# Gated linear attention loop: norms in one step, states in order, keys turned by DMA transposes

### Which function is being tuned?

```python
q = l2norm(x @ Wq)          # per head, 8 heads of 128
k = l2norm(x @ Wk)
v = x @ Wv
alpha = sigmoid(x @ Wg)     # a gate for each key column
# for each token t, S is 128 x 128 per head
S = alpha_t[:, None] * S + k_t[:, None] * v_t[None, :]
o_t = S.T @ q_t
...
x = layernorm(x + o @ Wo)
x = layernorm(x + bitlinear(gelu(bitlinear(x, w1, b1)), w2, b2))
```

### Which lines change?

The keys are turned by a DMA transpose on SyncE's queue into one of two buffers; the transposes on TensorE and the copy on ScalarE go. The loads of weight pieces are issued one step later in that queue. The query norm of a unit and the key norm of the next are formed together, in one PSUM bank of their own (no longer in the bank of the gates), with one clamp on VectorE and one logarithm and exponential on ScalarE. The states have four slots per unit in two sets; a block's scaling now follows its addition, and the key decay of the next unit stands between blocks 1 and 2. The output product starts all four blocks before it waits for the first state.

```diff
+            def turn_keys(u):                       # SyncE
+                n = unit(u)[3]
+                sp.wait_ge(key_dec, u + 1)
+                if u >= 2:
+                    sp.wait_ge(kv_mm, u - 1)
+                sp.dma_start_transpose(out=KT[u % 2][:, 0:n].rearrange("p (c n) -> p c n", n=128), in_=KD[:, 0:n]
+                                       ).then_inc(key_tt[u % 2], 16)
...
-            for u in range(-2, NU):
-                if u >= 1 and has_q(u - 1):
+            for u in range(-2, NU + 1):
+                if 0 <= u < NU:
+                    turn_keys(u)
+                if 1 <= u < NU and has_q(u - 1):
                     store_o(u - 1)
-                for _ in range(len(mean_pieces(u)) + len(tern_pieces(u))):
+                for _ in range(len(mean_pieces(u - 1)) + len(tern_pieces(u - 1)) if u > -2 else 0):
...
             def scale_v(u):                         # GpSimd
-                pool.wait_ge(key_rk, u + 1)
+                pool.wait_ge(nrm_r, u + 1)
...
             for u in range(-2, NU):
+                    scale_v(u + 1)
                     if has_q(u + 1):
                         low_part(u + 1)
-                    scale_v(u + 1)
...
             def gate(u):                            # TensorE
-                if u >= 2:
-                    pe.wait_ge(key_ncl, u - 1)
...
-            def turn_keys(u):
-                pe.wait_ge(key_dec, u + 1)
...
-                    tr = pe.transpose(ps_t[:, p * 128:(p + 1) * 128], KD[:, p * 128:(p + 1) * 128], c_iden[:])
-                tr.then_inc(key_tr)
...
+            def norms(u):
+                pe.wait_ge(nrm_cl, u)
+                if u and has_q(u - 1):
+                    pe.wait_ge(qry_lo, qn(u))
+                    for p in range(4):
+                        pe.matmul(ps_n[:, p:p + 1], SQQ.bitcast(BF16)[:, 256 * p + 1:256 * p + 256:2], c_ones[:, 0:1],
+                                  start=True, stop=False, skip_group_check=True)
+                        mm = pe.matmul(ps_n[:, p:p + 1], SQL[:, p * 128:(p + 1) * 128], c_ones[:, 0:1],
+                                       start=False, stop=True, skip_group_check=True)
+                if u < NU:
+                    pe.wait_ge(key_sq, u + 1)
+                    for p in range(unit(u)[3] // 128):
+                        mm = pe.matmul(ps_n[:, 4 + p:5 + p], SQK[:, p * 128:(p + 1) * 128],
+                                       c_ones[:, 0:1], start=True, stop=True, skip_group_check=True)
+                mm.then_inc(nrm_mm)
...
             def key_value(u):
-                pe.wait_ge(key_tt, u + 1)
+                pe.wait_ge(key_tt[u % 2], 16 * (u // 2 + 1))
...
             def outs(u):
                 for p in range(4):
-                    pe.matmul(ps_o[:, ps_], AM[:, ps_], VS[u % 2][:, ps_], start=True, stop=False)
+                    pe.matmul(ps_o[:, ps_], AM[:, ps_], VS[u % 2][:, ps_], start=(p == 0), stop=False,
+                              skip_group_check=True)
+                for p in range(4):
                     pe.wait_ge(st_dec, 4 * m + p + 1)
-                    mm = pe.matmul(ps_o[:, ps_], QD[m % 2][:, ps_], TS[:, ps_], start=False, stop=True)
+                    mm = pe.matmul(ps_o[:, ps_], QD[m % 2][:, ps_], TS[:, ps_], start=False, stop=True,
+                                   skip_group_check=True)
...
                 if u >= 0 and has_q(u):             # TensorE's order
                     scores(u)
-                    query_norm(u)
-                if u >= 0:
-                    turn_keys(u)
                 if 0 <= u + 1 < NU:
                     key(u + 1)
...
-                    key_norm(u + 1)
+                if u >= -1:
+                    norms(u + 1)
...
-                if u >= 0:                          # ScalarE's order
-                    key_turned(u)
-                    if has_q(u):
-                        query_rnorm(u)
...
-                if 0 <= u + 1 < NU:
-                    if has_q(u + 1):
-                        query_square(u + 1)
-                    key_rnorm(u + 1)
+                if u >= -1:
+                    rnorm(u + 1)
+                if 0 <= u + 1 < NU and has_q(u + 1):
+                    query_square(u + 1)
...
             def key_decay(u):                       # VectorE
-                    v.wait_ge(key_tr, u)
+                    v.wait_ge(key_tt[(u - 1) % 2], 16 * ((u - 1) // 2 + 1))
...
                     score_mask(u)
-                    query_clamp(u)
                 if u + 2 < NU:
                     scan(u + 2)
                 for i in jobs[0:1]:
                     clip(i)
                 if u >= 0:
-                    state_sums(u)
+                    for p in range(2):
+                        add_state(u, p)
+                        if has_q(u):
+                            scale_state(u, p)
                 if 0 <= u + 1 < NU:
                     key_decay(u + 1)
-                if 0 <= u + 1 < NU:
-                    if has_q(u + 1):
-                        query_decay(u + 1)
-                    key_clamp(u + 1)
+                if u >= 0 and has_q(u):
+                    for p in range(2, 4):
+                        add_state(u, p)
+                        scale_state(u, p)
+                if u >= -1:
+                    clamp(u + 1)
+                if 0 <= u + 1 < NU and has_q(u + 1):
+                    query_decay(u + 1)
                 if u >= 0 and has_q(u):
                     out_scale(u)
```

More of the change, by code:

```diff
@@ L88, in build_program @@
         dec_e, dec_p, dec_x = sem("dec_e"), sem("dec_p"), sem("dec_x")
[L90 to L93, removed]
+        key_mm, key_sq, key_dec, key_tt = sem("key_mm"), sem("key_sq"), sem("key_dec"), [sem("key_tt0"), sem("key_tt1")]
+        val_rk = sem("val_rk")
         qry_mm, qry_sq, qry_lo, qry_dec = sem("qry_mm"), sem("qry_sq"), sem("qry_lo"), sem("qry_dec")
-        qry_nmm, qry_ncl, qry_nln, qry_rn = sem("qry_nmm"), sem("qry_ncl"), sem("qry_nln"), sem("qry_rn")
+        nrm_mm, nrm_cl, nrm_ln, nrm_r = sem("nrm_mm"), sem("nrm_cl"), sem("nrm_ln"), sem("nrm_r")
         sc_mm, sc_mask, kv_mm, st_add, st_dec = (sem("sc_mm"), sem("sc_mask"), sem("kv_mm"),
@@ L132, in build_program @@
         SQK, SQQ, SQL = take16(512), take32(512), take16(512)
-        KD, KT, AM, TS = take16(512), take16(512), take16(512), take16(512)
+        KD, AM, TS = take16(512), take16(512), take16(512)
+        KT = [take16(512), below[:, 1040:1552]]
         QD = [take16(512), take16(512)]
@@ L136, in build_program @@
         OST = [take16(512), take16(512)]
-        RN = take32(4)
-        RS = take32(4 * 128)
+        RS = [take32(4 * 128), take32(4 * 128)]
         PP = [take32(8).rearrange("p (n k) -> p n k", k=2) for _ in range(3)]
         PX = [take32(4), take32(4)]
-        RK = [take32(4), take32(4)]
-        c_keep = take32(520)
+        NR = [take32(8), take32(8)]
+        c_keep = below[:, 0:1040].bitcast(F32)
         ST = [stg[:, k * 1024:(k + 1) * 1024] for k in range(6)]
@@ L198, in build_program @@
         ps_o = pt7[:].bitcast(F32)
-        ps_t = pt6[:, 0:512]
         def unit(u):
@@ L224, in qp, with norm_cols, norms_read @@
             return h * PT + max(r - NTP, 0)
+        def norm_cols(u):
+            return (0 if u and has_q(u - 1) else 4), (4 + unit(u)[3] // 128 if u < NU else 4)
+        def norms_read(u):
+            return u + 1 if u and has_q(u - 1) else u
         def halves(ap):
@@ L382, in low_part @@
                 pool.wait_ge(qry_sq, m + 1)
-                if m:
-                    pool.wait_ge(qry_nmm, m)
+                pool.wait_ge(nrm_mm, norms_read(u))
                 pool.tensor_tensor(SQL, SQQ, SQQ.bitcast(BF16)[:, 1:1024:2],
@@ L410, in scale_v @@
                 pool.tensor_tensor(VS[u % 2].rearrange("p (t n) -> p t n", n=128)[:, 0:np_, :], v3,
-                                   RK[u % 2][:, 0:np_].unsqueeze(2).broadcast_to([128, np_, 128]),
+                                   NR[u % 2][:, 4:4 + np_].unsqueeze(2).broadcast_to([128, np_, 128]),
                                    ALU.mult).then_inc(val_rk)
@@ L535, in key_value @@
                     ps_ = slice(p * 128, (p + 1) * 128)
-                    mm = pe.matmul(ps_u[:, ps_], KT[:, ps_], VS[u % 2][:, ps_], start=True, stop=True)
+                    mm = pe.matmul(ps_u[:, ps_], KT[u % 2][:, ps_], VS[u % 2][:, ps_], start=True, stop=True)
                 mm.then_inc(kv_mm)
@@ L545, in outs @@
                     ps_ = slice(p * 128, (p + 1) * 128)
-                    pe.matmul(ps_o[:, ps_], AM[:, ps_], VS[u % 2][:, ps_], start=True, stop=False)
+                    pe.matmul(ps_o[:, ps_], AM[:, ps_], VS[u % 2][:, ps_], start=(p == 0), stop=False,
+                              skip_group_check=True)
+                for p in range(4):
+                    ps_ = slice(p * 128, (p + 1) * 128)
                     pe.wait_ge(st_dec, 4 * m + p + 1)
```

(65 more changed lines are left out.)

### Where does the old version spend its time?

One profiled execution on the slowest core, in us unless ns is written; L12 is line 12 of the kernel. 1 busy time (PEld: TensorE's weight loads), 2 busy tenths in 40 slices (PEclk: granted clock), 3 DMA queues, 4 the chain that ended last, 5 costly groups with the idle time before them and its releaser, 6 DMA issues.

```text
span 1072.3 us, 17101 instructions; the slowest of 8 cores (1059.6 to 1072.3 us)
## 1 busy us (share of the span) xinstructions
PE 873.4 (81%) x4640; PEld 405.9 (38%) x4692; DVE 735.9 (69%) x1484; ACT 512.6 (48%) x904; POOL 153.6 (14%) x196
## 2 busy tenths in 40 slices
PE   2993877676777776776149899999999999999996
PEld 0441433333334333333014344444444444444442
DVE  0036666676668665666237898888889888888882
ACT  0333757676667565665114444453454345435441
POOL 4000221322133222222010000000000000000000
PEclk9997879898878898889569899999999999999999
DMA  9999757686767556443931334344234434511323
GB/s 131 149 260 314 218 150 177 181 195 160 189 163 185 128 139 120 132 118 83 215 77 40 79 79 80 78 99 96 61 81 99 86 76 96 99 37 43 69 65 93
DMA packets 175405, 132.39 MB, mean 123 GB/s; under 512 B 146256, under 2 KB 153552, under 8 KB 175184
## 3 DMA queue, kind: packets, MB, share of 16 engines
q1 hardware_dynamic: 142032, 116.09, 41.5%
q0 software_dynamic: 33280, 15.21, 12.7%
HBM read 108.72 MB, written 12.58 MB: 113 GB/s over the span
## 4 chain that ended last, share of the span: by engine, by line
PE 59%; issue 12%; DMA 11%; DVE 9%; ACT 5%; POOL 1%; DVEq 1%; SPq 0%; ACTq 0%; POOLq 0%
PE pt L605 21%; PE ps L596 20%; PE ps L461 7%; DMA stg<-w1t 6%; PE ps L586 5%; DMA xT<-xdm 4%; DVE work L922 3%; PE ps L471 3%; ACT stg L734 2%; DVE work L875 1%; PE ps L482 1%; PE ps L536 1%; DMA xT<-od 1%; ACT work L703 1%; DVE work L915 1%
## 5 line engine op out<-in xcount | busy, mean ns | idle before, releaser
L596 PE MATMUL ps<-tern,xT 128*128 128x512 fp8e4 x1024 | 231.5, 385 | 18.2 <-DMA xT<-xT 12.9
L596 PEld LDWEIGHTS ps<-tern,xT 128*128 128x128 bf16 x1024 | 101.2, 99 | 144.2 <-issue 27.5
L461 PE MATMUL ps<-xT,wts 128*128 128x512 bf16 (+1 forms) x310 | 88.8, 440 | 43.4 <-DVE work L897 41.6
L605 PE MATMUL pt<-tern,vt 128*128 128x512 fp8e4 x512 | 111.8, 379 | 0.0
L434 POOL TENSOR_TENSOR work<-work,stg 128x1024 f32<-128x1024 f32 x16 | 38.0, 2374 | 455.3 <-DVE work L1042 455.3
L1060 DVE SCALAR_TENSOR_TENSOR vt<-ps,scp,stg 128x512 f32<-128x512 f32 x128 | 89.7, 740 | 18.3 <-PE ps L596 18.0
L938 DVE TENSOR_REDUCE wmp<-stg 128x1 f32<-128x1024 f32 x35 | 42.5, 1215 | 76.3 <-DMA stg<-w1t 76.3
L447 PE MATMUL ps<-tern,xT 128*128 128x512 bf16 x283 | 65.7, 393 | 20.7 <-DMA xT<-xdm 18.2
L779 ACT ACTIVATE vt<-vt 128x1024 f32<-128x1024 f32 x64 | 66.0, 1053 | 31.6 <-DVE vt L1060 31.4
L1066 DVE TENSOR_REDUCE sct<-vt 128x1 f32<-128x1024 f32 x64 | 77.3, 1211 | 1.2 <-ACT vt L779 1.2
L471 PE MATMUL ps<-xT,wts 128*128 128x512 bf16 (+1 forms) x298 | 74.8, 398 | 2.4 <-issue 1.5
(11 more groups left out here) (128 smaller groups left out, 1370.2 us busy)
## 6 DMA issues: line engine op xcount, KB each, us to landing
stg<-w1t SPq DMA_DIRECT2D x64, 512.0 KB, 8.4
stg<-w2t SPq DMA_DIRECT2D x64, 512.0 KB, 4.2
wts<-xtm SPq DMA_DIRECT2D x16, 512.0 KB, 4.2
xT<-xdm POOLq DMA_DIRECT2D x4, 1024.0 KB, 35.7
od<-work SPq DMA_DIRECT2D x32, 128.0 KB, 4.7
out<-work SPq DMA_DIRECT2D x8, 512.0 KB, 2.9
out<-stg SPq DMA_DIRECT2D x8, 512.0 KB, 3.3
tern<-wv POOLq DMA_DIRECT2D x2, 1024.0 KB, 16.1
```

The source lines that it names most:

```text
L461: mm = pe.matmul(ps_g[:, 0:n], WG[h % 2][:, c * 128:(c + 1) * 128], xres[c][:, t0:t0 + n], start=(c == 0), stop=(c == DC - 1))
L596: mm = pe.matmul(ps[s % 4][:, 0:512], N1T[t % 2][:, c * 128:(c + 1) * 128], tern[:, c * 4096 + s * 512:c * 4096 + (s + 1) * 512], start=(c ...
L605: mm = pe.matmul(ps_z[half], N2F[t % 2][bb][:, c2 % 8 * 128:(c2 % 8 + 1) * 128], tern[:, 32768 + c2 * 1024 + half * 512:32768 + c2 * 1024 ...
```

### How fast was the old version?

| what | value |
|---|---|
| time, median of 3 | 1070.42 us |
| the profiled execution's own time | 1073.88 us |
| its span, slowest core | 1072.3 us (cores 1059.6 to 1072.3) |
| TensorE matmul busy | 873.4 us, 81% |
| VectorE busy | 735.9 us, 69% |
| ScalarE busy | 512.6 us, 48% |
| GpSimd busy | 153.6 us, 14% |
| DMA queue of SyncE | 116.09 MB, 41.5% of 16 engines' span |
| chain that ended last | PE 59%, issue 12%, DMA 11%, DVE 9%, ACT 5% |

### What was predicted before the run?

No engine is full in the attention loop: TensorE stands in short waits that VectorE and ScalarE end. Saving 0.6 us in each of 32 long units, about 20 us, little in short ones, gives 1050 us, range 1034 to 1072.

### Did it help?

Faster: a run takes 3.9% less time than it did.

The kernel after takes 1029.26 us (median of 4 runs, 1027.9 to 1032.94), the kernel before beside it 1071.43 us. The ratio is 0.9606 (95% interval 0.9572 to 0.9641): 42 us faster. The change is twice as large as forecast, and 5 us beyond the low end of the range. Some executions on this chip run several per cent longer, with the cores of one half of the chip at a lower granted clock (0.84 to 0.90 there where the other cores had 0.94, in two of four executions of the kernel that only adds before it scales), so all ratios, and the times of the experiments, are of executions without that.

What follows compares the result with a forecast made beforehand.

Steps and rivals of the forecast that it cites:

- the cost of the states: State sums on VectorE: start 0.6 us sooner, but key decay (0.68 us) and scaling after addition (0.3 us) make the last state 0.4 us later.
- The gates' wait: Gate matmuls on TensorE no longer wait for the key clamp: 0.94 us in the unit read, 33.9 us in 30 waits.
- VectorE takes back 0.3 to 0.5 us: End of a long unit: VectorE busy until about 336.5 us, next scores ready near 335.8, reducing the saving by 0.3 to 0.5 us.
- The 0.6 us forecast per long unit: Net saving claimed for each of 32 long (512-token) units of the attention loop, about 20 us in all.
- A short unit gains little: Short units of the attention loop: little gain claimed beside the 0.6 us per long unit; no size given.
- landing: Turned keys by DMA: land in 4 to 5 us, fitting the some 6 us before the key-value product where the queue isn't blocked.
- the late case: Transposes queue behind three 512 KB weight pieces, land 1 us late per long unit beyond savings: some 12 us lost, 1082 us; slower 0.14.

### Why the prediction had the direction right and the size wrong

The forecast was 1050 us (1034 to 1072), 20 us off before; the kernel took 1029.26 us, 42 us off, a ratio of 0.9606.

**The main cause of the gain is the pace of the state sums on VectorE, with the freed gate matmuls second.** Adding each block's state before scaling it, and nothing else, brought the kernel to 1043.65 and 1045.98 us where the kernel before took 1073.23 to 1076.24. The complete new state order gave a ratio of 0.9749, 27 us. The key norms in another PSUM bank, alone, gave 0.9882, 13 us. All of the norm and state changes together, with the keys still turned on TensorE, gave 0.959, the full gain.

**The step that failed: the cost of the states.** The prediction said that the last state would be ready 0.4 us later than before, since key decay (0.68 us) comes in between and each scaling follows its addition (0.3 us more). That counted operations and not the waits between them. Before, each scaling needed the result of the addition directly in front of it and started 0.45 us after it, against 0.26 us between independent operations. With the two kinds alternating so that neighbours are independent, eight operations take 2.06 us instead of 2.65 us: the last scaling, entered as 0.3 us later by its new place, starts 0.33 us earlier (1.80 us after the first operation instead of 2.13), and VectorE is free 0.59 us sooner, in each of 32 units. A part entered as a loss was the largest gain. The waits were to be seen in the timeline before, as two different distances between operations of the same 0.34 us length. The Trainium skill, page "VectorE: DVE Perf Modes", section "The DRAIN you can't avoid", states that a semaphore after each operation costs nothing extra in a row of copies. For a wait on the operation directly in front these traces show otherwise: it cost 0.19 us (0.45 less 0.26), and the measurement decides.

**The gates' wait: right, but it needs both halves of the change.** The prediction took the 33.9 us in 30 waits of the gate matmuls for the key clamp as removable, less what VectorE takes back. With the key norms moved to another bank alone, those waits vanished, the waits of the query norm for GpSimd's low part of the squared queries rose from 3.7 us in 5 times to 34.2 us in 24, and 13 us remained as gain. In the full change, with the query norm behind the next queries, this wait isn't among the loop's waits any more.

**VectorE takes back 0.3 to 0.5 us: mis-sized.** The prediction let VectorE be busy until 336.5 us and the next scores be ready at 335.8; that is 0.7 us, not the 0.3 to 0.5 that it took off. But VectorE also had slack that the prediction saw in one unit only: its waits for the scores were 35.4 us in 23 times in 320 us of the loop before. They are 4.3 us in 8 times in 300 us after. The output product's waits for the scaled states rose in the same stretches from 16.2 to 29.2 us. So VectorE does become the tighter engine, as said, but it first used up this slack. The 0.6 us forecast per long unit came to 1.7 to 2.4 us in three of a head's four long units.

**A short unit gains little: wrong.** The units of 256 tokens went from 9.4 to 6.7 us. With the keys turned on TensorE and all else as after, they take 8.7 us, so 2 us of it is the DMA transpose.

**The DMA transposes: landing right as a rule, wrong where it mattered.** The prediction had them land in 4 to 5 us, within 6 us of slack, and made the late case its rival to the other side. The median is 4.1 us, but the longest is 11.7 us, and the key-value product waited 52.5 us in 13 times. Of these, 32.4 us fall on the first long unit of a head, six times just after GpSimd has issued a later head's weights: the first long unit grew from 11.2 to 14.4 us while the others shrank. Another 9.8 us is the loop's last unit, where the transpose of 11.7 us went beside a 2 MB load of the output projection's weights. The prediction's late case named the weight pieces in SyncE's own queue and 1 us in every long unit; what came was 2.6 to 7.0 us once per head, beside loads of another queue. The net is zero: 1073.68 us with the DMA transposes alone where before took 1072.06 to 1077.31 (ratio 0.9994), and the same 0.96 with and without them in the full change. There the key-value product waits 60.5 us in 36 times for ScalarE's copy when TensorE turns the keys, so the DMA transposes took away many short waits and brought few long ones. With the head weights' loads left out (heads 2 to 7 then use those of heads 0 and 1) the DMA transposes are 1.1% ahead (0.9389 against 0.9496), so in the full change their gain exists and the loads take it back. The Trainium skill, page "DMA: Bandwidth & Descriptors", section "Issuing engines are not separate DMA queues", states that DMAs issued by different engines run on the same 16 DMA engines and interleave. The trace agrees: the loads are issued from GpSimd, the transposes from SyncE, and leaving out the head weights' loads lowers the transposes' median landing from 4.1 to 3.3 us.

**The clock, a term that the forecast didn't have.** 8 to 11 us of the state order's 27 to 30 us go beyond the 19 us that the pace itself explains. They come with a higher granted clock of TensorE, a mean of the levels 1.2 and 2.4 GHz. With each state added before it is scaled and nothing else, the loop was 19 us shorter on the one core whose clock hardly changed (0.89 before, 0.90 after), and 21 to 37 us shorter on the seven whose clock rose by 0.02 to 0.06.

Not settled: why the clock rose there. With the DMA transposes it is lower than with the keys turned on TensorE (0.87 against 0.91 in the loop), and what that costs no run isolates; nor does one explain fully why the transposes alone, with the gates still waiting for the clamp, bring nothing. Nor was it tried what makes the other eleven waits without the head loads.

### What carries over to other kernels?

In a row of small operations on one engine, look at the distances between starts, not at durations: where two chains can be interleaved so that no operation needs the one directly in front of it, the pace improves; here it took a second set of state slots. When a wait is removed, look at the next instruction in that engine's fixed order for the operand that it will now be too early for. A DMA moved into a loop must be priced at the busiest moment of the loop's traffic, here the change of heads and the loop's end, and not by its median landing time.

### What did the runs show of the hardware?

- VectorE: operations of 0.34 us on 128x128 tiles start every 0.26 us when independent, and 0.45 us after the start of the one directly in front when they need its result.
- A DMA transpose of 128x512 bf16 in SBUF took 2.4 us at best, 4.1 us at the median of the kernel after, 5.4 to 9.7 us beside strided weight loads of 3 x 256 KB, and 11.7 us beside a 2 MB load. It keeps SyncE's queue for 1.19 us at the median, nearly as long as one of 128x1024 does (1.23 us).
- Those strided 256 KB weight loads suffered too: the median landing of the third was 10.8 us before and 11.4 us with all of the change but the DMA transposes, and 20.3 us with them.
- With the keys turned by DMA, TensorE's mean granted clock in the loop of the slowest core was lower than with the turns on TensorE: 0.87 against 0.91, and 0.88 against 0.93 without the head loads. The key-value product's waits were fewer and longer there: 13 of 4.0 us on average against 36 of 1.7 us.
